# Activation of queries and keys: ScalarE's max(x, 0) and GpSimd's bounded exponential, added on GpSimd

## The chip, the core and the metric

The program runs on one core of one Trainium2 chip. The core has five engines with a queue of instructions each: TensorE (PE; its weight loads are PEld), VectorE (DVE), ScalarE (ACT), GpSimd (POOL) and SyncE (SP, which here only issues DMAs). They run side by side and wait for each other by semaphores. SBUF is the working memory, PSUM the eight banks into which matmuls write; GpSimd is given nothing from PSUM in this program. The metric is the device time of one execution in microseconds, as the median of the runs.

## The reference

An input x of 16 batches, 512 positions, 128 channels goes through an attention layer and a layer of experts. Each is wrapped as x = x + layernorm(f(layernorm(x))). The attention, cut to what the change touches:

```
qkv = x @ w_qkv.T + b_qkv                # 16 heads of width 8
q = elu(q) + 1.0                         # x > 0: x + 1, else exp(x)
k = elu(k) + 1.0
q = rope(q); k = rope(k)                 # pairs of channels turned by sin, cos
attn = softmax(q @ k.T * scale) @ v      # per batch and head, 512 x 512 scores
out = attn + depthwise convolution of v along the positions
```

elu(x) + 1 can be written max(x + 1, min(exp(x), 1)), or max(x, 0) + min(exp(x), 1); both give the same function.

## The kernel before

The attention stage is one loop over iterations t = -3 to 15, written out by hand: each engine has its own list of instructions, and the order in the lists is the order of execution. In iteration t the loop works on several batches at once. On batch t it computes the transposed scores (TensorE, tile psST), their exponentials (ScalarE, PR, line 974) and the weighted values (TensorE, psPV). On batch t+1 it computes the scores (TensorE, psS) whose row maxima VectorE takes (MX, line 1075); the maxima are needed for the exponentials one iteration later. Batch t+2 is prepared: its projections and everything that makes queries and keys of them. Batch t+3 is loaded and normalised. Behind it, batches t-1, t-2 and t-5 get their output normalisation, the gate (in even iterations from 4 on) and the scatter of rows to the experts (from iteration 5 on).

An iteration has 16 slots (s) of four tiles (j). In each tile position TensorE issues one psST matmul and one psS matmul, so that the two streams move together. psST has two banks: a psST matmul waits until the PR exponential two tiles earlier has read its bank. psS has three banks, freed by MX. After the matmuls of a slot comes at most one other job of TensorE, in one of two further banks (psM): in slot 1 the projection of the queries, in slot 2 that of the keys, in slots 3 and 4 transposes. ScalarE and VectorE have jobs of their own between tiles at fixed (s, j).

The steps that the change touches, for queries (w = 0) and keys (w = 1):

- ScalarE, end of slots 1 and 2 (line 906): EXQ = exp(projection + bias), read from psM.
- GpSimd, `floor` (line 1144): EXQ = min(EXQ, 1), in place.
- VectorE, `elu`, at the end of slots 2 and 3 (line 1002): EL = max(projection + (bias + 1), EXQ), read from psM and SBUF. It raises `qk_elu`, which frees the psM bank, lets SP turn the channel pairs (`turn`, a DMA of EL to RES) and lets GpSimd start.
- GpSimd, later in its list: ROT = EL * COS (line 1170), RES = RES * SIN (line 1173), ROT = ROT + RES (line 1176). Between `floor` and these stand the reciprocal root (lines 402, 406) and the normalisation (XN, line 446) of batch t-2 and, from iteration 5 on, four indirect scatters (line 465).
- ScalarE, end of slots 7 and 8 (line 914): PT = copy of ROT; then the remaining parts of a three-term split in bfloat16 (lines 1182, 918, 1185), stored and reloaded by SP for the scores of the next iteration.

After the attention comes the experts' stage, about a third of the time, which shares no instruction with the change.

Of the kernel before, what the change touches and what calls it, by code (L numbers as in the profile page):

```python
# [10 lines left out]
ALU = mybir.AluOpType  # L11
# [457 lines left out]
def attention(nc, ends, x_in, wqkvT, chan, ones, rope_cos, rope_sin, ident, numbers, count, gate_wT, gate_b,  # L469
# [4 lines left out]
    with es:  # L474
# [57 lines left out]
        qk_min = [sem(f"qk_min{w}") for w in range(2)]  # L532
        qk_elu = [sem(f"qk_elu{w}") for w in range(2)]
# [33 lines left out]
        def misc_bank(use):  # L567
# [4 lines left out]
        READER = {"xT": (2, xT_ready, 1, 1), "mT1": (0, mT_ready, 2, 2), "q": (2, qk_elu[0], 1, 1),  # L572
                  "O23": (-1, o_norm, 2, 2), "k": (2, qk_elu[1], 1, 1), "lepeT": (-1, y_ready, 1, 1),
# [294 lines left out]
        def _(act):  # L868
# [18 lines left out]
            def extra(t, s):  # L887
# [13 lines left out]
                if s in (1, 2) and prep.live:  # L901
                    w = s - 1
                    act.wait_ge(qk_psum[w], prep.done(1, 1))
                    if due(before := prep.done(1, 0)):
                        act.wait_ge(qk_elu[w], before)
                    nc.scalar.activation(EXQ[:, w, :], misc_bank("qk"[w])[:], ACT.Exp,
                                         bias=CHAN[:, w:w + 1]).then_inc(qk_exp[w], 1)
                if s in (7, 8) and prep.live:
# [74 lines left out]
        def _(dve):  # L983
# [11 lines left out]
            def elu(b, w):  # L995
                dve.wait_ge(qk_min[w], b.done(1, 1))

                if due(before := b.done(1, 0)):
                    dve.wait_ge(rot_cos[w], before)
                if due(before := b.done(1, 0)):  # L1000
                    dve.wait_ge(turned[w], 32 * before)
                nc.vector.scalar_tensor_tensor(out=EL[:, w, :], in0=misc_bank("qk"[w])[:], scalar=BP1[:, w:w + 1],
                                               in1=EXQ[:, w, :], op0=ALU.add, op1=ALU.max).then_inc(qk_elu[w], 1)

            def extra(t, s, j):

                nxt, prep, prev, far = t + 1, t + 2, t + (-1), t + 3
                if s in (2, 3) and j == 3 and prep.live:
                    elu(prep, s - 2)
# [12 lines left out]
                if s == 4 and j == 1 and far.live:  # L1022
                    dve.wait_ge(x_loaded[far.par], far.done_par(16))
                    for qc in range(QC):
                        last = nc.vector.bn_stats(ST0[:, qc, :], X[:, far.number() * QC + qc, :])
                    last.then_inc(stats0, 1)
                if s == 5 and j == 1 and far.live:
                    dve.wait_ge(stats0, far.done(1, 1))

# [56 lines left out]
        def _(pool):  # L1086
# [54 lines left out]
            def floor(b, w):  # L1141

                pool.wait_ge(qk_exp[w], b.done(1, 1))
                nc.gpsimd.tensor_scalar(EXQ[:, w, :], EXQ[:, w, :], 1.0, -BIG, ALU.min, ALU.max).then_inc(qk_min[w], 1)

# [966 lines left out]
```

## Time and profile before

| | |
|---|---|
| median of 3 runs | 1271.33 us (1270.02 to 1273.74) |
| profiled execution | 1273.93 us, span of its instructions 1272.1 us |
| busy, PE / DVE / ACT / POOL | 84% / 84% / 73% / 67% of the span |
| granted TensorE clock, mean | 0.962 of full speed |
| MX (line 1075) | 1024 instructions, 646.6 us |
| PR (line 974) from psST | 986 instructions, 535.6 us |

The span is the time from the first to the last instruction of one profiled execution. Busy times are sums over stages with different limits, so a share of 84% does not yet say that an engine sets the end. "Idle before" is the time for which an engine stood still ahead of an instruction, and the releaser is what ended it. An instruction's time in the trace runs until its result is out; the next of the same engine often starts some 0.1 us earlier.

### The profile page before, as it was taken

What the parts mean: (1) busy time and instruction counts of PE and PEld (TensorE: products, weight loads), DVE (VectorE), ACT (ScalarE), POOL (GpSimd) and SP (SyncE); (2) the same over time, 40 slices, a digit from 0 to 9 for tenths busy, and PEclk for the clock granted to TensorE, in tenths of its full rate; (3) what the DMA queues carried; (4) which work ended last, traced back from release to release, by engine and by line L of the source; (5) the groups of instructions that cost most, each with busy time, mean ns of one, the idle gap of its engine ahead of it and who ended that gap; (6) DMA issues with size and microseconds to landing.
All of it is one profiled execution on the core that took longest, in us unless ns stands there. A gap on an engine that the chain in (4) does not pass through costs nothing. (4 is left out here: it accounts for less than half of the span.)

```text
span 1272.1 us, 21832 instructions
## 1 busy us (share of the span) xinstructions
PE 1067.6 (84%) x6376; PEld 449.2 (35%) x6376; DVE 1073.5 (84%) x2448; ACT 934.6 (73%) x1736; POOL 857.0 (67%) x1136
## 2 busy tenths in 40 slices
PE   1498989999999999999999999898899999887800
PEld 0122222222322222222222222222677788666500
DVE  2498899999999999999999999972787888899843
ACT  1127888888888888788788878788689898677612
POOL 5445466676688787788788878554466645888675
PEclk9999999999999999999999999998899999999955
DMA  2553332432423334324233233203134644445322
GB/s 67 121 139 111 97 83 66 113 86 64 116 78 103 92 104 109 93 79 127 66 110 99 84 94 96 60 19 120 40 96 148 207 136 144 128 145 151 99 64 79
DMA packets 108982, 128.19 MB, mean 101 GB/s; under 512 B 14224, under 2 KB 81844, under 8 KB 108596
## 3 DMA queue, kind: packets, MB, share of 16 engines
q1 hardware_dynamic: 98848, 105.94, 29.5%
q0 software_dynamic: 8192, 16.79, 4.7%
q10 hardware_dynamic: 1824, 4.06, 0.9%
q8 instruction: 52, 0.85, 0.3%
q14 instruction: 66, 0.54, 0.1%
HBM read 58.85 MB, written 59.51 MB: 93 GB/s over the span
## 5 line engine op out<-in xcount | busy, mean ns | idle before, releaser
L1075 DVE TENSOR_REDUCE MX<-psS 128x1 f32<-128x512 f32 x1024 | 646.6, 678 | 66.4 <-PE psS L762 64.2
L974 ACT ACTIVATE PR<-psST 128x512 f32<-128x512 f32 x986 | 535.6, 599 | 128.5 <-PE psST L750 126.3
L762 PE MATMUL psS<-KS,QS 48*128 48x512 bf16 x1024 | 371.9, 401 | 40.3 <-DMA KS<-scratch_parts 23.4
L750 PE MATMUL psST<-QS,KS 51*128 51x512 bf16 x986 | 338.9, 387 | 42.5 <-ACT PR L974 26.4
L776 PE MATMUL psPV<-PR,V 128*32 128x512 f32 x2048 | 276.2, 611 | 5.8 <-ACT PR L974 1.0
L750 PEld LDWEIGHTS psST<-QS,KS 51*128 51x128 bf16 x986 | 78.5, 93 | 401.0 <-ACT PR L974 368.9
L1967 POOL DMA_INDIRECT SHARED<-scratch_y,FROM x128 | 131.7, 1029 | 43.6 <-issue 36.2
L465 POOL DMA_INDIRECT scratch_x<-XN,POSI x128 | 130.6, 1020 | 36.2 <-issue 32.8
L762 PEld LDWEIGHTS psS<-KS,QS 48*128 48x128 bf16 x1024 | 87.1, 93 | 103.0 <-DVE MX L1075 71.8
L1505 PE MATMUL psH<-XH,WS 128*128 128x512 f32 x164 | 73.4, 448 | 2.0 <-ACT A L1606 1.6
L776 PEld LDWEIGHTS psPV<-PR,V 128*32 128x32 f32 x2048 | 40.9, 108 | 77.0 <-issue 63.9
L1606 ACT ACTIVATE A<-psH,DS 128x512 f32<-128x512 f32 x92 | 63.3, 688 | 5.9 <-PE psH L1507 1.5
L1185 POOL TENSOR_TENSOR PT<-RES,PT 128x512 bf16<-128x512 f32 x32 | 37.0, 1160 | 43.0 <-ACT PT L918 43.0
L1507 PE MATMUL psH<-XH,WS 128*128 128x512 f32 x164 | 65.5, 399 | 0.0
L1506 PE MATMUL psH<-XL,WS 128*128 128x512 f32 x164 | 65.3, 398 | 0.0
L1926 POOL TENSOR_SCALAR L<-L 128x512 f32<-128x512 f32 x33 | 21.3, 645 | 52.7 <-DVE L L1722 51.6
L1525 PE MATMUL psY<-DS,HA 128*128 128x128 f32 x368 | 50.8, 282 | 5.5 <-DVE HA L1738 5.2
L1113 POOL TENSOR_SCALAR MP<-MX 128x32 bf16<-128x32 f32 x32 | 7.0, 219 | 71.3 <-DVE MX L1075 71.3
L446 POOL TENSOR_SCALAR XN<-X,MV,RS 128x128 f32<-128x128 f32 x64 | 51.5, 813 | 1.8
L1525 PEld LDWEIGHTS psY<-DS,HA 128*128 128x128 f32 x368 | 47.8, 194 | 14.0 <-DVE HA L1738 11.5
L406 POOL TENSOR_TENSOR RS<-VE,NHALF 128x4 f32<-128x4 f32 x48 | 49.7, 1035 | 4.0
L1192 POOL TENSOR_SCALAR XN<-X,MV,RS 128x128 f32<-128x128 f32 x64 | 50.2, 794 | 1.8
(213 smaller groups left out, 1906.2 us busy)
## 6 DMA issues: line engine op xcount, KB each, us to landing
scratch_parts<-PT SPq DMA_DIRECT2D x192, 128.0 KB, 2.4
QS<-scratch_parts SPq DMA_DIRECT2D x64, 192.0 KB, 3.3
KS<-scratch_parts SPq DMA_DIRECT2D x64, 192.0 KB, 4.2
XR<-scratch_x SPq DMA_DIRECT2D x46, 256.0 KB, 2.8
scratch_y<-YR SPq DMA_DIRECT2D x46, 256.0 KB, 2.0
RES<-EL SPq DMA_DIRECT2D x64, 128.0 KB, 2.0
scratch_x<-ZERO SPq DMA_DIRECT2D x18, 256.0 KB, 2.3
X<-in_x SPq DMA_DIRECT2D x16, 256.0 KB, 4.8
```

The costliest lines, as they stand in the source:

```text
L465: self.nc.gpsimd.indirect_dma_start(self.XG[int(b.c >= SPAN)][:, :], bass.IndirectOffsetOnAxis(ap=at, axis=0), self.XN2[:, b.c % 4, qc, :] ...
L750: nc.tensor.matmul(bank(st_banks(t), k)[:], KS[t.par][rows, h // 2, kc * P:(kc + 1) * P], QS[t.par][rows, h // 2, :], start=True, stop=Tru ...
L762: nc.tensor.matmul(bank(psS, k)[:], QS[b.par][rows, h // 2, qc * P:(qc + 1) * P], KS[b.par][rows, h // 2, :], start=True, stop=True).then_ ...
L776: last = nc.tensor.matmul(psPV[VW * j:VW * j + VW, :], V[b.par][:, kc, HG * g + j, :], PR[:, s % 2, j, :], start=(kc == 0 and g % 2 == 0), ...
L974: nc.scalar.activation(PR[:, s % 2, HEAD_AT[j], :], bank(st_banks(t), k)[:], ACT.Exp, scale=SCALE).then_inc(st_exp, 1)
L1075: nc.vector.tensor_reduce(out=MX[:, qc, h:h + 1], in_=bank(psS, k)[:], axis=AX.X, op=ALU.max).then_inc(s_max, 1)
L1505: nc.tensor.matmul(ps[:], matrix(p, 0, m, gl), XH[:, p % 2, :], start=True, stop=False)
L1506: nc.tensor.matmul(ps[:], matrix(p, 0, m, gl), XL[:, p % 2, :], start=False, stop=False)
L1507: nc.tensor.matmul(ps[:], matrix(p, 1, m, gl), XH[:, p % 2, :], start=False, stop=True).then_inc(h3_psum if m else h1_psum, 1)
L1525: last = nc.tensor.matmul(psY[:, q * P:(q + 1) * P], HA[:, p % HA_BUFS, q * P:(q + 1) * P], down_rows(p)[:, 0:C], start=routed(p), stop=ro ...
L1606: nc.scalar.activation(A1[:, p % 2, gl, :], hidden_bank(4 * p + 2 * gl)[:], ACT.Identity, bias=bias(p, 0, gl)).then_inc(a1_ready, 1)
L1967: nc.gpsimd.indirect_dma_start(GOT[:, b % G_BUFS, k, qc, :], None, YG[st][:, :], bass.IndirectOffsetOnAxis(ap=FROM[:, k, b * QC + qc:b * Q ...
```

## The change

ScalarE computes, right after each EXQ, a Relu of the same bank with the same bias into EL (`qk_linear`). GpSimd, after its minimum in `floor`, adds EXQ to EL in place and raises `qk_elu`. VectorE's `elu` is gone. The psM bank is now freed by ScalarE's Relu, the waits that protect EL from being overwritten go to ScalarE, and VectorE gets two waits of its own for what the removed ones had implied.

```
-        READER = {..., "q": (2, qk_elu[0], 1, 1), ..., "k": (2, qk_elu[1], 1, 1), ...
+        READER = {..., "q": (2, qk_linear[0], 1, 1), ..., "k": (2, qk_linear[1], 1, 1), ...
...
                     nc.scalar.activation(EXQ[:, w, :], misc_bank("qk"[w])[:], ACT.Exp,
                                          bias=CHAN[:, w:w + 1]).then_inc(qk_exp[w], 1)
+                    if due(before := prep.done(1, 0)):
+                        act.wait_ge(rot_cos[w], before)
+                        act.wait_ge(turned[w], 32 * before)
+                    nc.scalar.activation(EL[:, w, :], misc_bank("qk"[w])[:], ACT.Relu,
+                                         bias=CHAN[:, w:w + 1]).then_inc(qk_linear[w], 1)
...
-            def elu(b, w):
-                dve.wait_ge(qk_min[w], b.done(1, 1))
...
-                nc.vector.scalar_tensor_tensor(out=EL[:, w, :], in0=misc_bank("qk"[w])[:], scalar=BP1[:, w:w + 1],
-                                               in1=EXQ[:, w, :], op0=ALU.add, op1=ALU.max).then_inc(qk_elu[w], 1)
...
-                if s in (2, 3) and j == 3 and prep.live:
-                    elu(prep, s - 2)
...
                     dve.wait_ge(x_loaded[far.par], far.done_par(16))
+                    if due(before := far.done(1, 0)):
+                        dve.wait_ge(aggr0, before)
...
                     dve.wait_ge(stats0, far.done(1, 1))
+                    if due(before := far.done(1, 0)):
+                        dve.wait_ge(xn_ready, before)
...
                 nc.gpsimd.tensor_scalar(EXQ[:, w, :], EXQ[:, w, :], 1.0, -BIG, ALU.min, ALU.max).then_inc(qk_min[w], 1)
+                pool.wait_ge(qk_min[w], b.done(1, 1))
+                pool.wait_ge(qk_linear[w], b.done(1, 1))
+                nc.gpsimd.tensor_tensor(EL[:, w, :], EL[:, w, :], EXQ[:, w, :], ALU.add).then_inc(qk_elu[w], 1)
```

The order on three engines, in iteration 6. Line numbers behind the edit differ by a few between the two kernels. First ScalarE from slot 0 to slot 4, before (XT is the turned input of batch t+2, PR the exponentials of the scores, MT the copy of the transposed maxima):

```order
L898 ACTIVATE XT<-psM 128x512
L974 ACTIVATE PR<-psST 128x512 x4
L906 ACTIVATE EXQ<-psM,CHAN 128x512
L974 ACTIVATE PR<-psST 128x512 x4
L906 ACTIVATE EXQ<-psM,CHAN 128x512
L974 ACTIVATE PR<-psST 128x512 x4
```

and the same place in the changed kernel:

```order
L899 ACTIVATE XT<-psM 128x512
L980 ACTIVATE PR<-psST 128x512 x4
L907 ACTIVATE EXQ<-psM,CHAN 128x512
L912 ACTIVATE EL<-psM,CHAN 128x512
L980 ACTIVATE PR<-psST 128x512 x4
L907 ACTIVATE EXQ<-psM,CHAN 128x512
L912 ACTIVATE EL<-psM,CHAN 128x512
L980 ACTIVATE PR<-psST 128x512 x4
```

Each Relu (EL) stands between an EXQ and the first PR of the next slot; no other load of a function table stands in the list.

GpSimd from the minimum to the rotation's sum of the queries, before:

```order
L1144 TENSOR_SCALAR EXQ<-EXQ 128x512
L402 TENSOR_SCALAR VE<-MV 128x4
L406 TENSOR_TENSOR RS<-VE,NHALF 128x4
L1144 TENSOR_SCALAR EXQ<-EXQ 128x512
L446 TENSOR_SCALAR XN<-X,MV,RS 128x128 x4
L465 DMA scratch_x<-XN,POSI 45568x128 x4
L1170 TENSOR_TENSOR ROT<-EL,COS 128x512 x2
L1173 TENSOR_TENSOR RES<-RES,SIN 128x512
L1176 TENSOR_TENSOR ROT<-ROT,RES 128x512
```

and after:

```order
L1142 TENSOR_SCALAR EXQ<-EXQ 128x512
L1145 TENSOR_TENSOR EL<-EL,EXQ 128x512
L402 TENSOR_SCALAR VE<-MV 128x4
L406 TENSOR_TENSOR RS<-VE,NHALF 128x4
L1142 TENSOR_SCALAR EXQ<-EXQ 128x512
L1145 TENSOR_TENSOR EL<-EL,EXQ 128x512
L446 TENSOR_SCALAR XN<-X,MV,RS 128x128 x4
L465 DMA scratch_x<-XN,POSI 45568x128 x4
L1171 TENSOR_TENSOR ROT<-EL,COS 128x512 x2
L1174 TENSOR_TENSOR RES<-RES,SIN 128x512
L1177 TENSOR_TENSOR ROT<-ROT,RES 128x512
```

Two additions now stand ahead of the normalisation (XN), the scatters (scratch_x) and the rotation (ROT).

VectorE in slots 1 to 4, before (GE belongs to the gate, MV and ST to layer norms):

```order
L331 TENSOR_TENSOR GE<-LG,GM 128x64
L1075 TENSOR_REDUCE MX<-psS 128x1 x2
L302 BN_AGGR MV<-ST 128x2 x4
L1075 TENSOR_REDUCE MX<-psS 128x1 x2
L1002 SCALAR_TENSOR_TENSOR EL<-psM,BP,EXQ 128x512
L1075 TENSOR_REDUCE MX<-psS 128x1 x4
L1002 SCALAR_TENSOR_TENSOR EL<-psM,BP,EXQ 128x512
L1075 TENSOR_REDUCE MX<-psS 128x1 x2
L1025 BN_STATS ST<-X 128x6 x4
```

and after:

```order
L331 TENSOR_TENSOR GE<-LG,GM 128x64
L1073 TENSOR_REDUCE MX<-psS 128x1 x2
L302 BN_AGGR MV<-ST 128x2 x4
L1073 TENSOR_REDUCE MX<-psS 128x1 x8
L1021 BN_STATS ST<-X 128x6 x4
```

Eight MX now stand in a row where two elu divided them.

## Rows read from the trace of the kernel before

**Rows 1.** Windows, iterations 2 and 6: stretch, length, busy us (x instructions) per engine.

```profile
192.62:242.06 49.44, 46.08 (x304) 13.33 (x303) 45.88 (x99) 41.52 (x81) 32.87 (x48) 1.00 0.33 83
...
392.55:444.89 52.34, 48.34 (x313) 14.25 (x311) 50.72 (x117) 41.87 (x82) 42.10 (x58) 1.00 0.34 94
```

**Rows 2.** Groups by line up to 900 us: busy, mean ns | idle before.

```profile
L1002 DVE SCALAR_TENSOR_TENSOR EL<-psM,BP,EXQ 128x512 f32<-128x512 f32 x32 | 23.6, 737 | 12.7 <-POOL EXQ L1144 12.7
```

**Rows 3.** Timeline, ScalarE, iteration 6: start, length in us [idle before <-releaser].

```profile
398.67 0.69 ACT L906 ACTIVATE EXQ<-psM,CHAN 128x512 f32<-128x512 f32 x1 [0.40 <-PE psM L843]
399.26 1.07 ACT L974 ACTIVATE PR<-psST 128x512 f32<-128x512 f32 x2
...
401.87 0.69 ACT L906 ACTIVATE EXQ<-psM,CHAN 128x512 f32<-128x512 f32 x1 [0.26 <-PE psM L843]
```

**Rows 4.** Timeline, TensorE, iteration 6, between the two EXQ of rows 3.

```profile
400.39 0.39 PE L750 MATMUL psST<-QS,KS 51*128 51x512 bf16 x1
...
400.71 1.12 PE L843 MATMUL psM<-XT,WQKV 128*128 128x512 f32 x2
```

**Rows 5.** Timeline, VectorE, iteration 6, end of slot 3.

```profile
405.25 0.73 DVE L1002 SCALAR_TENSOR_TENSOR EL<-psM,BP,EXQ 128x512 f32<-128x512 f32 x1
405.91 1.27 DVE L1075 TENSOR_REDUCE MX<-psS 128x1 f32<-128x512 f32 x2
```

**Rows 6.** Timelines, iteration 2, slots 5 to 8: GpSimd, ScalarE, VectorE.

```profile
210.72 1.26 POOL L1176 TENSOR_TENSOR ROT<-ROT,RES 128x512 f32<-128x512 f32 x1
...
210.43 2.16 ACT L974 ACTIVATE PR<-psST 128x512 f32<-128x512 f32 x4 [0.95 <-PE psST L750]
213.31 2.16 ACT L974 ACTIVATE PR<-psST 128x512 f32<-128x512 f32 x4 [0.72 <-PE psST L750]
...
217.23 0.63 ACT L914 ACTIVATE PT<-ROT 128x512 bf16<-128x512 f32 x1
...
219.18 2.48 DVE L1075 TENSOR_REDUCE MX<-psS 128x1 f32<-128x512 f32 x4 [0.35 <-PE psS L762]
```

**Rows 7.** Timeline, GpSimd, iteration 5, from the first minimum to the sum.

```profile
350.09 0.61 POOL L1144 TENSOR_SCALAR EXQ<-EXQ 128x512 f32<-128x512 f32 x1 [1.15 <-ACT EXQ L906]
351.81 0.20 POOL L402 TENSOR_SCALAR VE<-MV 128x4 f32<-128x4 f32 x1 [1.10 <-DVE MV L302]
...
353.29 0.62 POOL L1144 TENSOR_SCALAR EXQ<-EXQ 128x512 f32<-128x512 f32 x1 [0.18 <-ACT EXQ L906]
354.01 3.14 POOL L446 TENSOR_SCALAR XN<-X,MV,RS 128x128 f32<-128x128 f32 x4
...
366.29 1.26 POOL L1176 TENSOR_TENSOR ROT<-ROT,RES 128x512 f32<-128x512 f32 x1
```

**Rows 8.** Timelines, iteration 5, slots 7 and 8: ScalarE, VectorE.

```profile
367.65 0.63 ACT L914 ACTIVATE PT<-ROT 128x512 bf16<-128x512 f32 x1
...
369.66 2.48 DVE L1075 TENSOR_REDUCE MX<-psS 128x1 f32<-128x512 f32 x4 [0.28 <-PE psS L762]
```

**Rows 9.** Timelines, iteration 6, slots 7 and 8: GpSimd, ScalarE, VectorE.

```profile
416.21 1.26 POOL L1176 TENSOR_TENSOR ROT<-ROT,RES 128x512 f32<-128x512 f32 x1
...
417.50 0.63 ACT L914 ACTIVATE PT<-ROT 128x512 bf16<-128x512 f32 x1
...
419.43 1.87 DVE L1075 TENSOR_REDUCE MX<-psS 128x1 f32<-128x512 f32 x3
```

**Rows 10.** Timelines, the first batch before the loop is full: GpSimd, TensorE.

```profile
22.73 0.61 POOL L1144 TENSOR_SCALAR EXQ<-EXQ 128x512 f32<-128x512 f32 x1 [6.15 <-ACT EXQ L906]
...
25.14 2.50 POOL L1170 TENSOR_TENSOR ROT<-EL,COS 128x512 f32<-128x512 f32 x2
...
47.07 1.03 PE L762 MATMUL psS<-KS,QS 48*128 48x512 bf16 x3 [23.44 <-DMA KS<-scratch_parts]
```

**Rows 11.** Timelines, iteration 6, slot 1: GpSimd, VectorE.

```profile
398.27 1.27 POOL L1139 TENSOR_TENSOR SHARED<-SHARED,TAP 128x512 f32<-128x512 f32 x1
...
398.72 0.91 DVE L331 TENSOR_TENSOR GE<-LG,GM 128x64 f32<-128x64 f32 x1
```

More of the change, by code:

```diff
@@ L532, in attention @@
         qk_min = [sem(f"qk_min{w}") for w in range(2)]
+        qk_linear = [sem(f"qk_linear{w}") for w in range(2)]
         qk_elu = [sem(f"qk_elu{w}") for w in range(2)]
@@ L568, in misc_bank @@
             return psM[MISC.index(use) % 2]
-        READER = {"xT": (2, xT_ready, 1, 1), "mT1": (0, mT_ready, 2, 2), "q": (2, qk_elu[0], 1, 1),
-                  "O23": (-1, o_norm, 2, 2), "k": (2, qk_elu[1], 1, 1), "lepeT": (-1, y_ready, 1, 1),
+        READER = {"xT": (2, xT_ready, 1, 1), "mT1": (0, mT_ready, 2, 2), "q": (2, qk_linear[0], 1, 1),
+                  "O23": (-1, o_norm, 2, 2), "k": (2, qk_linear[1], 1, 1), "lepeT": (-1, y_ready, 1, 1),
                   "mT0": (1, mT_ready, 2, 1), "O01": (0, o_norm, 2, 1), "V": (1, v_ready, 1, 1),
@@ L993, in _ @@
             dve.wait_ge(ones_set, 1)
-            def elu(b, w):
-                dve.wait_ge(qk_min[w], b.done(1, 1))
[L998 to L1001, printed above, removed]
-                nc.vector.scalar_tensor_tensor(out=EL[:, w, :], in0=misc_bank("qk"[w])[:], scalar=BP1[:, w:w + 1],
-                                               in1=EXQ[:, w, :], op0=ALU.add, op1=ALU.max).then_inc(qk_elu[w], 1)
             def extra(t, s, j):
                 nxt, prep, prev, far = t + 1, t + 2, t + (-1), t + 3
-                if s in (2, 3) and j == 3 and prep.live:
-                    elu(prep, s - 2)
                 if s == 5 and j == 3 and prev.live:
```

## The prediction

> **What bounds the kernel now.** Read first the busy time by stage: it says which engine is nearly full, and in which kind of iteration. An iteration of the attention loop works on batch t, with 16 slots of 4 tiles. The first row of [rows 1] is iteration 2, without routing work: VectorE is busy 45.88 of 49.44 us. The second is iteration 6, with the gate's small operations: 50.72 of 52.34 us. So VectorE is nearly the bound in the even iterations from 4 on; in the others about 3.5 us are idle. GpSimd goes from 32.87 to 42.10 us, since from iteration 5 on it also issues the scatters.
>
> A share does not tell what an edit is worth, so the timelines around the edited instructions come next: of ScalarE and TensorE in slots 1 to 3 [rows 3, 4], of VectorE there [rows 5], and then forward to where GpSimd hands the rotated projections back to ScalarE in slot 7 [rows 7 to 9]. The reader is to look for two things there. Between the first and the second EXQ of a pair, ScalarE and TensorE run as one closed chain. And ROT's sum ends only 0.1 us before ScalarE's copy of it starts.
>
> **The change part by part.** *VectorE loses the elu*, 32 x 737 ns [rows 2]. In its stream one costs 0.66 us: the next MX starts 405.91 - 405.25 after it [rows 5]. Two in each of the 14 iterations 0 to 13 make 18.5 us, the most that can be gained there.
>
> *ScalarE gains a Relu behind each EXQ.* The trace has no Relu. The nearest row is the EXQ itself, from the same bank with the same bias: 0.69 us, with the next instruction 0.59 us after its start [rows 3]. I take 0.59. Free is the lower end (ScalarE is idle 0.40 us before an EXQ), 0.69 the upper. What lies behind it on ScalarE is the next slot's PR, and for that TensorE waits. The chain of one slot, from rows 3 and 4: EXQ 398.67, then two PR from 399.26 to 400.33, then the psST matmul at 400.39, for which the second PR has to free a bank, then the projection at 400.71, then the next EXQ at 401.87. Nowhere is there a gap over 0.1 us, although every engine shows idle time nearby. A Relu between EXQ and PR makes each of the two passes 0.6 us longer: TensorE and ScalarE come 1.2 us later into slot 3.
>
> What of this is left by slot 4? In iteration 6 the second EXQ comes at 402.47, PR of slot 3 at 403.65; its second PR ends at 404.73, the fourth score tile is written at about 405.2 (matmul 0.39), and MX of slot 4 can start at about 405.8. Before it starts at 405.91 [rows 5]. So VectorE's 1.32 us turn into a wait for TensorE, and the gain in slots 2 and 3 is near 0.
>
> *Iterations 0 to 3.* VectorE has no backlog to cover the 1.2 us. In iteration 2 ScalarE waits 0.95 us in slot 5, where slot 6 shows 0.72 [rows 6]; only the difference, 0.2, can be won back, and in slot 8 MX waits 0.35 us for TensorE already. So 1.0 us each, 4.0 for four; the ends are 0.4 (VectorE's own delay at slot 4) and 1.2. Iteration 4 has the gate and VectorE lags; I take 0.4.
>
> *GpSimd gains an addition behind each minimum.* The nearest row is its own addition of the same shape and type, 1.26 us [rows 7, 9]; VectorE's 0.74 for the elu [rows 2] is the other end. Nothing is moved to another queue, but everything behind it on GpSimd waits: the second normalisation, four scatters, and both rotations. Iteration 5, from rows 7: minimum 350.09 to 350.70, addition 350.8 to 352.1. The idle 1.10 us before VE cover most of this first one: VE starts 0.35 late. The second minimum needs the second EXQ, which is 0.6 late by the first Relu, so it starts at 353.9 instead of 353.29; the addition ends at 355.9, and XN starts at 356.0 instead of 354.01. GpSimd then has no wait up to ROT's sum, so this ends at 369.5 instead of 367.55, while ScalarE's copy started at 367.65 [rows 8]. ScalarE stalls 1.9 us in slot 7.
>
> What is late next? After the copy (0.63 less 0.1 of overlap, as between the rows of rows 3) comes the first PR of slot 8 (0.6), then a psST matmul and the score tile issued with it (about 0.5): MX can go on at 371.15 instead of 369.66, and that MX waited for TensorE before as well [rows 8]. So 1.5 us for an iteration like this. There are five (5, 7, 9, 11, 13): 7.5; the ends are 0.6 (GpSimd's delay hidden, the Relus' 1.2 less 0.6 of wait) and 1.96 each. In iteration 6 the copy waits on the sum just as closely (417.47 to 417.50), but VectorE lags: its first MX of slot 8 starts at 419.43, the third about 1.2 later at 420.6 [rows 9]. With a copy at 419.4 the tile comes at 421.0, so 0.4 us; four such (6, 8, 10, 12) make 1.7, the ends 0 and 1.9 each. In iterations 0 to 4 GpSimd's delay is hidden: in iteration 2, without scatters, the sum is done at 211.98 and its copy starts at 217.23 [rows 6].
>
> *Fill and end.* Before the loop nothing hides GpSimd. The first minimum starts at 22.73 and takes 0.61, the rotation starts at 25.14 [rows 10]. With two minima and two additions back to back, 0.61 + 1.26 twice and some 0.1 between them, it starts at 26.9: 1.7 us later. TensorE's first scores at 47.07 wait for the data of this chain [rows 10], so 1.7 are paid (ends 0.5 and 2.6). In iteration -1 VectorE alone saves an elu, 0.66; I take -0.5. The last two iterations and the experts' stage do not change. The two waits added on VectorE name results of the iteration before and cost nothing. In SP's queue the loads behind the turning DMAs wait for a later slot anyway.
>
> The GpSimd addition may also hold VectorE. The row: GE, 64 elements, takes 0.91 us on VectorE and ends at 399.63, just after GpSimd's addition from 398.27 to 399.54 [rows 11]. The Trainium skill, GPSIMD Engine Reference, section Specifications, says that GpSimd's SBUF interfaces are shared with VectorE, with contention for VectorE's instructions with two SBUF inputs; the trace agrees with the 0.91 us. By that rule the sum stays what it is as long as no instruction of this kind meets an addition that it did not meet before. The new additions of iteration 6 come, worked out as for iteration 5, at about 400.3 to 401.6 and 404.0 to 405.2; VectorE then has MX and BN_AGGR, as the order shows, each with one input, so I add nothing.
>
> **Sum.** 1.7 - 0.5 + 4.0 + 0.4 + 7.5 + 1.7 = 14.8 us. The profiled execution took 1273.9 us (span 1272.1 and 1.8 around it) and would take 1288.7. It is 2.6 us over the median of the runs, 1271.3, from which I predict 1286.
>
> **The rivals.** (1) *VectorE is the bound and is relieved.* If TensorE and ScalarE have over 0.6 us of reserve in each of slots 1 and 2, the elus' 18.5 us come back, less 1.7 in the fill: about 1254.5. For it: VectorE is the fullest engine in iteration 6 [rows 1], and it shows no wait in slots 2 and 3 there [rows 5]. Against it: the closed chain of rows 3 and 4. It decides from the point at which the PR behind the Relu is not the one that frees TensorE's bank. 0.08, with half of that gain counted too.
> (2) *Everything is hidden but the fill.* ScalarE's idle time takes the Relus, VectorE's backlog the stalls in slot 7: 1.7 to 3 us, 1273. For it: ScalarE is idle 7.9 us in iteration 2 and 10.5 in iteration 6 [rows 1]. Against: the 0.1 us in rows 8. 0.13.
> (3) *GpSimd becomes the engine that sets the pace.* Then each iteration from 5 to 13 pays both additions, 2 x 1.36 with the 0.1 ahead of each: 24.5, with 4.4 in iterations 0 to 4 and 1.2 at the start 30.1 us: 1301. For it: GpSimd is behind ScalarE in slot 7. Against: it is idle for 52.34 - 42.10 = 10.2 us of iteration 6 [rows 1], so a delay need not go on into the next iteration. 0.11.
> Forecast: 0.68.
>
> **How the numbers follow.** About 0.3% (3.8 us) is what a measurement can tell from no change. Faster, under 1267.5, is rival 1: 0.08. Within: rival 2, less a little that lands over 1275, and the lowest end of the forecast: 0.13. Slower: the rest, 0.79. The forecast's own range, with its terms at their ends not all at once, is 1278 to 1294 (low: 0.4 in iterations 0 to 3 and 0.6 in the five odd ones; high: 1.96 and 1.9 in some). Eight in ten needs a part of rivals 2 and 3: 1274 to 1297. All 32 Relus and additions on the path would be 62 us; nothing on the page supports that.
>
> **What would show it.** Right: in the new trace the wait of ScalarE's copy PT<-ROT on GpSimd, paid almost only in the fill now, comes to some 1.5 to 2 us in each of iterations 5 to 13; EXQ to EXQ takes 3.8 us instead of 3.20; VectorE waits for TensorE in slot 3; iterations 0 to 3 are 1 us longer, odd ones from 5 about 1.5, even ones about 0.4; the first MX comes 1.7 us later. Wrong: EXQ to EXQ stays under 3.5 us, or that copy shows no wait, or the even iterations get shorter by about 1 us. A Relu much over 0.69 or an addition much off 1.27 us breaks the prices themselves.

## The result and the profile after

The changed kernel takes 1290.52 us (median of 6 runs, 1289.01 to 1293.5), the kernel before 1273.31 in the same session: 17.2 us more by the medians, and a ratio of the runs of 1.0141 (95% interval 1.0125 to 1.0158). The profiled execution took 1290.16 us, its span 1288.4.

The windows come first again, here iterations 2, 5, 6 and 7 (stretch, length, busy us and instructions of PE, PEld, DVE, ACT, POOL, granted clock, DMA share, GB/s):

```profile
193.35:243.10 49.75, 45.81 (x304) 13.16 (x303) 44.70 (x96) 42.66 (x83) 35.47 (x50) 1.00 0.33 82
344.90:395.58 50.68, 45.59 (x304) 13.13 (x302) 45.64 (x101) 42.86 (x83) 42.20 (x56) 1.00 0.35 96
395.58:448.79 53.21, 48.10 (x313) 14.05 (x311) 48.60 (x116) 43.13 (x84) 44.50 (x60) 0.97 0.33 92
448.79:501.07 52.28, 47.07 (x304) 13.26 (x302) 47.03 (x101) 42.87 (x83) 42.89 (x58) 0.97 0.35 103
```

Beside [rows 1], iteration 6 has lost 2.12 us of VectorE's work (50.72 to 48.60) and is 0.9 us longer. And the clock, 1.00 in both rows of before, is 0.97 from iteration 6 on. Iteration 7 was 49.62 us before and is 52.28.

The groups of the three edited instructions, and of the two waits to look at (busy, mean ns | idle before it and what ended it):

```profile
L1073 DVE TENSOR_REDUCE MX<-psS 128x1 f32<-128x512 f32 x1024 | 647.5, 680 | 111.5 <-PE psS L763 109.1
...
L1145 POOL TENSOR_TENSOR EL<-EL,EXQ 128x512 f32<-128x512 f32 x32 | 40.5, 1266 | 2.7
...
L912 ACT ACTIVATE EL<-psM,CHAN 128x512 f32<-128x512 f32 x32 | 21.8, 681 | 0.0
...
L920 ACT ACTIVATE PT<-ROT 128x512 bf16<-128x512 f32 x32 | 20.2, 633 | 34.1 <-POOL ROT L1177 34.1
```

The prices are as taken: addition 1266 ns, Relu 681 ns in its row. ScalarE's copy PT<-ROT now waits 34.1 us for GpSimd in all, where it was 17.6 before (both include some 17 us of the fill). ScalarE in slots 1 to 3 of iteration 6, the place of [rows 3]:

```profile
401.71 0.69 ACT L907 ACTIVATE EXQ<-psM,CHAN 128x512 f32<-128x512 f32 x1 [0.40 <-PE psM L844]
402.30 0.68 ACT L912 ACTIVATE EL<-psM,CHAN 128x512 f32<-128x512 f32 x1
402.87 2.16 ACT L980 ACTIVATE PR<-psST 128x512 f32<-128x512 f32 x4
405.49 0.69 ACT L907 ACTIVATE EXQ<-psM,CHAN 128x512 f32<-128x512 f32 x1 [0.46 <-PE psM L844]
```

EXQ to EXQ is 405.49 - 401.71 = 3.78 us, where it was 3.20. A Relu costs ScalarE 402.87 - 402.30 = 0.57. VectorE has free time there now and can't use it (same iteration, slot 3):

```profile
405.84 1.29 DVE L1073 TENSOR_REDUCE MX<-psS 128x1 f32<-128x512 f32 x2 [0.52 <-PE psS L763]
407.76 2.48 DVE L1073 TENSOR_REDUCE MX<-psS 128x1 f32<-128x512 f32 x4 [0.63 <-PE psS L763]
```

Now slots 7 to 9 of iteration 7, GpSimd, then ScalarE, then TensorE:

```profile
474.18 1.27 POOL L1177 TENSOR_TENSOR ROT<-ROT,RES 128x512 f32<-128x512 f32 x1
...
475.48 0.63 ACT L920 ACTIVATE PT<-ROT 128x512 bf16<-128x512 f32 x1 [1.99 <-POOL ROT L1177]
...
473.87 1.06 PE L777 MATMUL psPV<-PR,V 128*32 128x512 f32 x8
476.65 0.39 PE L751 MATMUL psST<-QS,KS 51*128 51x512 bf16 x1 [1.72 <-ACT PR L980]
...
478.70 1.94 PE L777 MATMUL psPV<-PR,V 128*32 128x512 f32 x8
480.57 0.60 PE L751 MATMUL psST<-QS,KS 51*128 51x512 bf16 x1
```

The sum ends at 475.45, the copy waits 1.99 us for it, and TensorE stands idle 1.72 us behind the copy. What follows was not in the forecast: the same eight matmuls of L777 take 1.94 instead of 1.06 us, a score matmul 0.60 instead of 0.39. The windows say why (columns as above):

```profile
476.00:479.00 3.00, 2.20 (x16) 1.00 (x20) 1.78 (x3) 3.00 (x7) 2.57 (x5) 0.94 0.38 98
479.00:482.40 3.40, 3.40 (x20) 0.61 (x12) 2.54 (x5) 2.33 (x6) 2.76 (x5) 0.55 0.53 144
482.40:485.00 2.60, 2.60 (x22) 0.90 (x20) 2.60 (x8) 2.30 (x5) 1.16 (x1) 1.00 0.28 71
```

The granted clock is 0.55 in the middle stretch, that is, mostly at the lower of its two levels, 1.2 instead of 2.4 GHz. It falls so at this place in all eight iterations from 6 to 13, where TensorE stands idle 1.53 to 1.74 us behind the copy; in iteration 5, with 1.20 us, it does not. Before, it fell twice in the attention loop, in iterations 10 and 12, with no idle time of TensorE over 0.55 us there.

Where the 17 us are, by the length of the iterations (from its first MX to the next iteration's, profiled executions):

| stretch | before | after | difference | forecast |
|---|---|---|---|---|
| up to the first MX | 47.71 | 49.13 | +1.42 | +1.7 |
| iteration -1 | 46.01 | 45.35 | -0.66 | -0.5 |
| iterations 0 to 3 | 197.48 | 198.08 | +0.6 | +4.0 |
| iteration 4 | 52.03 | 52.34 | +0.3 | +0.4 |
| 5, 7, 9, 11, 13 | 246.66 | 260.78 | +14.1 | +7.5 |
| 6, 8, 10, 12 | 210.63 | 212.91 | +2.3 | +1.7 |
| iteration 14 and the experts | 471.6 | 469.8 | -1.8 | 0 |

The last row is no effect: the experts' stage, which no kernel here touches, took 420.5 to 424.0 us in the twelve profiles below.

### The profile page after: what moved, and what is told of

Same layout as the page of the kernel before. It is cut to its first block and busy times, and to the rows that moved or that the text cites. A ratio compares the mean times of both kernels' runs of the same rounds, so it can differ in the third digit from the quotient of the medians.

```text
span 1288.4 us, 21911 instructions
## 1 busy us (share of the span) xinstructions
PE 1062.7 (82%) x6376; PEld 442.5 (34%) x6376; DVE 1055.1 (82%) x2416; ACT 954.0 (74%) x1768; POOL 895.9 (70%) x1168
## 5 line engine op out<-in xcount | busy, mean ns | idle before, releaser
L751 PE MATMUL psST<-QS,KS 51*128 51x512 bf16 x986 | 347.5, 391 | 70.1 <-ACT PR L980 50.4
L777 PE MATMUL psPV<-PR,V 128*32 128x512 f32 x2048 | 279.4, 618 | 5.6 <-ACT PR L980 1.0
L777 PEld LDWEIGHTS psPV<-PR,V 128*32 128x32 f32 x2048 | 41.1, 109 | 78.6 <-issue 64.5
L1186 POOL TENSOR_TENSOR PT<-RES,PT 128x512 bf16<-128x512 f32 x32 | 37.1, 1161 | 40.9 <-ACT PT L924 40.9
L1193 POOL TENSOR_SCALAR XN<-X,MV,RS 128x128 f32<-128x128 f32 x64 | 50.2, 794 | 1.8
```

Of the source, the lines that this page charges most:

```text
L751: nc.tensor.matmul(bank(st_banks(t), k)[:], KS[t.par][rows, h // 2, kc * P:(kc + 1) * P], QS[t.par][rows, h // 2, :], start=True, stop=Tru ...
L777: last = nc.tensor.matmul(psPV[VW * j:VW * j + VW, :], V[b.par][:, kc, HG * g + j, :], PR[:, s % 2, j, :], start=(kc == 0 and g % 2 == 0), ...
```

## The experiments

Theory A, the forecast: the Relu lengthens a closed chain, so VectorE's relief turns into a wait, and GpSimd's additions make ScalarE wait in slot 7. Theory B, formed on the trace after: that wait brings the halved clock, and this is the part that was missed. The rivals: VectorE's elu was worth nothing anyway; ScalarE and GpSimd had room, and something else is late. Differences below are to the kernel before as timed in the same session (1272.1 to 1272.6 us).

**The two halves added to the kernel before.** First only the Relu, into a spare tile:

```diff
                                          bias=CHAN[:, w:w + 1]).then_inc(qk_exp[w], 1)
...
+                    nc.scalar.activation(LIN[:], misc_bank("qk"[w])[:], ACT.Relu,
+                                         bias=CHAN[:, w:w + 1]).then_inc(qk_linear[w], 1)
...
             def elu(b, w):
                 dve.wait_ge(qk_min[w], b.done(1, 1))
+                dve.wait_ge(qk_linear[w], b.done(1, 1))
```

> The kernel before with one addition: behind each EXQ (the exponential of a projection) ScalarE also computes the Relu of the same projection into a spare tile that nobody reads, at the place of the changed kernel. VectorE keeps its elu, which here also waits for that Relu. So this is the first half of the change without VectorE's relief and without GpSimd's additions. Theory (the Relu lies in the closed chain EXQ, PR, PR, psST, projection, next EXQ): EXQ to EXQ goes from 3.20 to about 3.8 us as in the changed kernel, some 0.4 to 1.0 us come to each of the 14 iterations 0 to 13, and the time is 1279 to 1287 us beside 1273.3 before; no wait of some 1.5 us of the copy of ROT in slot 7, and no more halved-clock stretches than before. Rival (ScalarE has idle time for it in slots 2 to 5, 30% of its span): plus 0 to 2 us, EXQ to EXQ stays near 3.2 us, 1273 to 1275 us.

Measured: 1281.34 us, +8.8 (ratio 1.0072, 1.0055 to 1.0089). EXQ to EXQ is 3.77 to 3.78 us, the copy doesn't wait, and the clock doesn't fall in iterations 1 to 14. Slot 3 takes 3.78 us in iterations 0 to 4 where it took 3.20. The chain stands.

Then only the addition:

```diff
 nc.gpsimd.tensor_scalar(EXQ[:, w, :], EXQ[:, w, :], 1.0, -BIG, ALU.min, ALU.max).then_inc(qk_min[w], 1)
...
+nc.gpsimd.tensor_tensor(SUM[:], SUM[:], EXQ[:, w, :], ALU.add).then_inc(qk_sum[w], 1)
```

> The kernel before with one addition: behind each minimum GpSimd also adds EXQ to a spare tile that nobody reads (128x512 f32, as the changed kernel's addition, 1.27 us there). ScalarE has no Relu, VectorE keeps its elu. Theory (the additions push GpSimd's rotation back by 1.9 us or more, and ScalarE's copy of ROT in slot 7 waits for it): the copy waits 1 to 2 us in iterations 5 to 13, EXQ to EXQ stays at 3.20 us, the halved-clock stretches of 3.41 us behind the wait appear in most iterations from 6 to 13, and the time is 1281 to 1288 us. Rival A (GpSimd, 67% busy before, has room for it): plus 0 to 2 us. Rival B (the waits come, the clock doesn't fall): plus 4 to 8 us, 1277 to 1281.

Measured: 1282.08 us, +9.5 (1.0066 to 1.0101). The copy waits 0.8 to 1.66 us in iterations 5 to 13, and EXQ to EXQ is 3.20 to 3.34, as the theory has it. But the clock fell in two iterations only, 8 and 13, so that point missed; iteration 6, with the wait below, kept 1.00. This is ScalarE's wait and not TensorE's: TensorE was late there too, held by VectorE's MX, and stood still 0.64 us at most (1.53 us in the changed kernel's iteration 6).

```profile
422.03 0.63 ACT L917 ACTIVATE PT<-ROT 128x512 bf16<-128x512 f32 x1 [1.66 <-POOL ROT L1184]
```

**What the relief is worth.** The kernel before without the elu, nothing in its place:

```diff
-                if s in (2, 3) and j == 3 and prep.live:
-                    elu(prep, s - 2)
...
-nc.gpsimd.tensor_scalar(EXQ[:, w, :], EXQ[:, w, :], 1.0, -BIG, ALU.min, ALU.max).then_inc(qk_min[w], 1)
+nc.gpsimd.tensor_scalar(EL[:, w, :], EXQ[:, w, :], 1.0, -BIG, ALU.min, ALU.max).then_inc(qk_elu[w], 1)
```

> The kernel before without VectorE's elu (14 x 2 x some 0.66 us in the iterations 0 to 13), and nothing in its place: EL is the bounded exponential alone, so max(x, 0) and its addition are left out and the output isn't the reference's. It bounds what VectorE's relief is worth when ScalarE and GpSimd get nothing more to do. Theory (slots 2 and 3 are bounded by the chain EXQ, PR, PR, psST, projection, EXQ, with 3.20 us from one EXQ to the next, and not by VectorE): slot 2 goes from 3.40 to 3.2 us, slot 3 from 3.20 to 2.4 to 3.1, some 0.2 to 0.9 us an iteration, 3 to 12 us in all: 1261 to 1270 us. Rival (VectorE bounds there, 1.32 us an iteration): 1254 us. The other rival, nothing at all: 1272.

Measured: 1257.63 us, -14.5 (0.9873 to 0.9906). My figure of 3 to 12 was too low: iterations 0 to 4 gain the 0.6 us that the chain lets through, but the even ones from 6 on gain 2.1 to 2.7, since VectorE's backlog there is worked off in later slots (slot 8 of iteration 6 goes from 3.49 to 2.66). The chain itself does stay at 3.20 us, in iteration 2:

```profile
197.32 0.69 ACT L906 ACTIVATE EXQ<-psM,CHAN 128x512 f32<-128x512 f32 x1 [0.40 <-PE psM L843]
...
200.52 0.69 ACT L906 ACTIVATE EXQ<-psM,CHAN 128x512 f32<-128x512 f32 x1 [0.26 <-PE psM L843]
```

So the relief is worth something (and by itself it makes the copy wait 0.58 to 1.08 us in iterations 5 to 13, since ScalarE comes there sooner), and the three parts by themselves come to -14.5 + 8.8 + 9.5 = +3.8, not +17.2. The rest arises where they meet. Two kernels take the pairs.

**The relief with one half each.** Without the additions:

```diff
-                nc.gpsimd.tensor_scalar(EXQ[:, w, :], EXQ[:, w, :], 1.0, -BIG, ALU.min, ALU.max).then_inc(qk_min[w], 1)
-                pool.wait_ge(qk_min[w], b.done(1, 1))
                 pool.wait_ge(qk_linear[w], b.done(1, 1))
-                nc.gpsimd.tensor_tensor(EL[:, w, :], EL[:, w, :], EXQ[:, w, :], ALU.add).then_inc(qk_elu[w], 1)
+                nc.gpsimd.tensor_scalar(EXQ[:, w, :], EXQ[:, w, :], 1.0, -BIG, ALU.min, ALU.max).then_inc(qk_elu[w], 1)
```

> The changed kernel without GpSimd's additions: EL stays the Relu alone, the minimum is still computed, so min(exp, 1) is left out of the sum and the output isn't the reference's. What is left of the change is VectorE's relief and ScalarE's Relu in its place. Theory (the Relu's longer chain, EXQ to EXQ 3.78 us, takes back all that the relief gave, the waits in slot 7 and the halved clock are the additions' alone): iterations 0 to 4 as in the changed kernel (0.3 us over before), the copy of ROT waits under 0.3 us, no halved clock in slots 8 and 9, odd iterations 49.4, even ones 51.9 us: 1269 to 1274 us, as before the change. Rival A (the longer chain alone makes slot 7 wait): 1278 us or more. Rival B (the relief, worth 14.5 us without Relu and additions, still pays here beside the Relu's 8.8): 1264 to 1268 us.

Measured: 1273.12 us, ratio 1.0004 (0.999 to 1.0018). The Relu takes back all that the relief gave, and the clock holds. One point missed: the copy still waits 0.71 to 1.21 us, not under 0.3. As in the kernel without the elu, ScalarE comes there sooner than before. Without the Relu:

```diff
-                    nc.scalar.activation(EL[:, w, :], misc_bank("qk"[w])[:], ACT.Relu,
-                                         bias=CHAN[:, w:w + 1]).then_inc(qk_linear[w], 1)
...
-                nc.gpsimd.tensor_tensor(EL[:, w, :], EL[:, w, :], EXQ[:, w, :], ALU.add).then_inc(qk_elu[w], 1)
+                nc.gpsimd.tensor_tensor(EL[:, w, :], EXQ[:, w, :], EXQ[:, w, :], ALU.add).then_inc(qk_elu[w], 1)
```

> The changed kernel without ScalarE's Relu: GpSimd adds EXQ to itself in place of EL, so max(x, 0) is left out and the output isn't the reference's. What is left of the change is VectorE's relief and GpSimd's additions. Theory (GpSimd's rotation comes 2 us later against a TensorE and a ScalarE that come sooner, so the copy of ROT waits longer than beside the elu, 1.5 to 3 us in iterations 5 to 13, and the clock falls there in most of them): EXQ to EXQ 3.20 us, 14 to 22 us over the kernel that only leaves out the elu (1257.6): 1272 to 1280 us, so that the additions alone eat the whole relief. Rival (the additions cost what they cost beside the elu, 9.5 us): 1265 to 1269 us, few halved-clock stretches.

Measured: 1282.31 us, +10.0 (1.0046 to 1.0108), 24.5 over the kernel without the elu and over the 1272 to 1280 forecast. The copy waits 1.60 to 2.13 us, and the clock fell in seven of the nine iterations:

```profile
389.39:442.69 53.30, 49.18 (x313) 14.31 (x311) 48.71 (x116) 41.84 (x82) 43.99 (x60) 0.94 0.34 92
548.00:597.86 49.86, 45.32 (x304) 13.13 (x302) 45.68 (x102) 41.69 (x81) 42.70 (x58) 1.00 0.36 97
```

Additions that cost 9.5 us beside the elu cost 24.5 without it: there the copy waits longer (beside the elu 0.8 to 1.66 us), and the clock falls seven times instead of two. How the 15 us divide between these was not tested.

**The halved clock.** The changed kernel, TensorE given matmuls in its idle 1.72 us:

```diff
                                 values(t, s - 1)
+                            if s == 8 and 5 <= t.c < 14:
+                                misc_freed(pe, t, "lepeT")
+                                for _ in range(7):
+                                    nc.tensor.matmul(misc_bank("lepeT")[:], KS[t.par][0:ROWS_ALL, HALF // 2, 0:P],
+                                                     QS[t.par][0:ROWS_ALL, HALF // 2, :], start=True, stop=True)
```

> The changed kernel with 7 matmuls of 128x512 bf16 more on TensorE (about 1.5 us in all) in slot 8 of iterations 5 to 13, behind the values' matmuls, whose result nobody reads: they lie in the 1.72 us in which TensorE waits for ScalarE there. ScalarE's wait for GpSimd stays. Theory (the granted clock falls to half because TensorE stood idle there): the granted clock stays at 1.00 in slots 8 and 9, the values' group takes 1.07 instead of 1.94 us, slot 9 of the odd iterations comes from about 4.0 back to 3.1 us, and the time is 1281 to 1285 us. Rival (the clock falls for another reason, or its fall is covered): no gain, 1289 to 1292 us, or more if the added matmuls come in the way.

Measured: 1281.83 us, +9.3 where the changed kernel has +17.2, with 1.7 us more work in each of these iterations. ScalarE's wait is what it was; the clock is 1.00 in iterations 5 to 13. The same place in iteration 7, ScalarE, then TensorE:

```profile
475.45 0.63 ACT L925 ACTIVATE PT<-ROT 128x512 bf16<-128x512 f32 x1 [1.98 <-POOL ROT L1182]
...
474.85 1.68 PE L865 MATMUL psM<-QS,KS 51*128 51x512 bf16 x7
476.62 0.39 PE L751 MATMUL psST<-QS,KS 51*128 51x512 bf16 x1
...
478.67 1.06 PE L777 MATMUL psPV<-PR,V 128*32 128x512 f32 x8
479.67 0.39 PE L751 MATMUL psST<-QS,KS 51*128 51x512 bf16 x1
```

The next psST starts at 476.62, as without the added matmuls (476.65), and from there on everything runs at full clock. Theory B holds, and about half of the loss is the clock: 7.9 of the 17.2 us by the medians, and 10.1 us by the length of iterations 6 to 13 in the two profiles.

**GpSimd's order.** The scatter that stands ahead of the rotation is moved behind the residuals (L1183, GpSimd's first subtractions of the three-term split; the third parts, L1186, are its second ones):

```diff
-                if out.live:
-                    ends.scatter(pool, out, 0)
...
                         nc.gpsimd.tensor_tensor(RES[:, w, :], ROT[:, w, :], PT[:, w, 0, :], ALU.subtract).then_inc(resid[w], 1)
+                if out.live:
+                    ends.scatter(pool, out, 0)
...
```

> The changed kernel with one move on GpSimd: the scatter of four tiles (L465, 4 x 0.96 us, 465.37 to 470.3 in iteration 7) stands behind the residuals L1183 instead of ahead of the rotation's sums. Nothing is left out. Theory (the late sums L1177 make ScalarE wait 1.5 to 2.0 us in iterations 5 to 13, and that wait brings the halved clock): both go, iterations 5 to 13 come back to within 0.3 to 0.6 us of before, 11 to 14 us of the 17.2 are won: 1276 to 1280 us. Rival (the sums aren't the cause, or the scatter only puts off the third parts L1186 and what waits on them by the same 5 us): 1288 to 1293 us, with a new wait behind L1186.

Measured: 1289.08 us, +16.5: no gain in sum, and two opposite effects. The copy waits nowhere in iterations 0 to 13 and the odd iterations are back at 49.4 us. The even ones go to 56.6 to 56.9. There VectorE is held, and this is not the wait that the rival named (iteration 6: VectorE, then GpSimd):

```profile
430.49 2.76 DVE L342 TENSOR_TENSOR CAND<-CAND,TAB 128x64 f32<-128x64 f32 x1
...
429.89 0.95 POOL L465 DMA_INDIRECT scratch_x<-XN,POSI  x1 [0.30 <-issue]
430.87 2.28 POOL L1187 TENSOR_TENSOR PT<-RES,PT 128x512 bf16<-128x512 f32 x2
```

L342, a step of the gate's ranking, has 64 elements and two inputs in SBUF; in the changed kernel it takes 0.21 us. Here it ends 0.1 us after the second of two GpSimd subtractions in a row. In the changed kernel GpSimd waits for ScalarE's copies between these (1.72 us in iteration 6). The clock then fell as well, in each of the four even iterations. Then the same move in the odd iterations alone:

```diff
-                if out.live:
+                if out.live and t.c % 2 == 0:
                     ends.scatter(pool, out, 0)
...
+                if out.live and t.c % 2 == 1:
+                    ends.scatter(pool, out, 0)
...
```

> The changed kernel with the first scatter (L465, four tiles) behind the residuals in the odd iterations alone; the even ones keep it ahead of the rotation. Nothing is left out. The kernel with the late scatter in all iterations had its odd iterations back at 49.4 us (52.3 to 53.3 in the changed kernel) and its even ones at 56.6 (53.2), where VectorE's L342 ran 2.76 instead of 0.21 us beside two third parts of GpSimd in a row. Theory (in odd iterations the late sums alone are the cause; the even ones' loss is VectorE held by GpSimd, which has nothing to do with the odd ones): odd iterations 49.4, even ones as in the changed kernel at 53.2, 13 to 14 us won: 1275 to 1278 us. Rival (the scatter's place in one iteration pays in the next): even iterations grow by 1 us or more, 1281 us or above.

Measured: 1284.64 us, +12.5, over the 1275 to 1278 forecast. The odd iterations are at 49.4, but the even ones went to 54.7 to 55.6, and their copy waits 3.15 us: the odd iteration hands GpSimd over later (its first minimum starts 9.18 us into iteration 6, in the changed kernel 7.10). The rival had this right, though not its size. So the iterations can't be set one by one here. Then the first scatter right ahead of the second one, in all iterations:

```diff
                 if out.live:
+                    ends.scatter(pool, out, 0)
+                if out.live:
                     ends.scatter(pool, out, 1)
```

> The changed kernel with the first scatter of each iteration put right ahead of the second one, behind the third parts L1186 and the normalising of XN, so that eight tiles are scattered in a row. Nothing is left out. Theory (as in the kernel with the scatter behind the residuals, but here the third parts keep ScalarE's copies between them, so that VectorE's L342 isn't held by two in a row): no wait of ScalarE's copy in slot 7, no halved clock in slots 8 and 9, odd iterations 49.4 us, even ones 52.0 to 52.6, 14 to 18 us won on the changed kernel: 1272 to 1277 us. Rival (GpSimd has no room at the iteration's end: eight scatters push the second additions of X and the split of the maxima into the next iteration): a new wait on the maxima's split in slot 1 or 2, 1282 us or more.

Measured: 1274.97 us, +2.9 (1.0008 to 1.0031), with the clock at 1.00 in iterations 5 to 13: 14.3 of the 17.2 us won back by one move. The copy still waits some 0.8 us in the even iterations from 6 on, where none was forecast. What is left over is partly the rival's: X's addition on GpSimd is late, and VectorE waits for it in slot 1, which takes 5.46 to 5.64 us in the even iterations instead of 4.12.

```profile
402.18 0.87 DVE L294 BATCH_NORM_STATS2 ST<-X 128x6 f32<-128x128 f32 x4 [2.07 <-POOL X L436]
```

**The Relu out of the chain.** As the last one, and the Relu behind the second PR of the next slot:

```diff
...
                                                  scale=SCALE).then_inc(st_exp, 1)
+                        if j == 1 and s in (2, 3) and (t + 2).live:
+                            linear(t + 2, s - 2)
```

> The changed kernel with two moves: the first scatter right ahead of the second one, and ScalarE's Relu of a projection behind the second PR of the next slot instead of right behind its EXQ. Nothing is left out. Theory (the closed chain EXQ, PR, PR, psST, projection, EXQ is what the Relu lengthened; behind the two PRs it lies outside that chain): EXQ to EXQ goes from 3.78 back to about 3.2 us, slot 2 from 3.78 to 3.2 to 3.4, 0.3 to 0.6 us an iteration over 14 iterations on top of what the scatter's move gives, 4 to 8 us less than that kernel: about 1266 to 1271 us, under the kernel before. Rival (ScalarE has no free 0.6 us in slots 2 and 3 wherever the Relu stands): the same time as with the scatter's move alone, within 2 us.

Measured: 1269.87 us, -2.2 (0.9967 to 0.999). ScalarE in iteration 2, with as many instructions as in the changed kernel:

```profile
199.01 0.69 ACT L907 ACTIVATE EXQ<-psM,CHAN 128x512 f32<-128x512 f32 x1 [0.40 <-PE psM L844]
199.59 1.07 ACT L982 ACTIVATE PR<-psST 128x512 f32<-128x512 f32 x2
200.54 0.70 ACT L957 ACTIVATE EL<-psM,CHAN 128x512 f32<-128x512 f32 x1
201.11 1.10 ACT L982 ACTIVATE PR<-psST 128x512 f32<-128x512 f32 x2
202.21 0.69 ACT L907 ACTIVATE EXQ<-psM,CHAN 128x512 f32<-128x512 f32 x1
```

In iterations 0 to 5 EXQ to EXQ is 3.20 us again, slot 2 goes from 3.78 to 3.20 (in iteration 5 from 3.65 to 3.06), and iterations 1 to 5 are 0.7 us shorter each. From iteration 6 on, where slot 1 is as long as without the move (5.46 to 5.63 us in even iterations), nothing is gained.

**Two places for the scatter's second half.** Two of its four tiles stay ahead of the rotation, and the Relu stands behind the second PR as in the kernel before this. In one kernel the other two go to the second scatter:

```diff
-                    ends.scatter(pool, out, 0)
+                    ends.scatter(pool, out, 0, (0, 1))
...
                 if out.live:
+                    ends.scatter(pool, out, 0, (2, 3))
+                if out.live:
                     ends.scatter(pool, out, 1)
```

> The changed kernel with the Relu behind the second PR of the next slot (as in the kernel that came to 1269.9) and the first scatter halved: two of its four tiles stay ahead of the rotation, two go right ahead of the second scatter. Nothing is left out. Theory (2.5 us earlier sums are enough for the copy in slot 7, and only 2.5 instead of 5 us are pushed to the iteration's end, so slot 1 of the even iterations comes from 5.46 back towards 4.1 us): 1262 to 1268 us. Rival (GpSimd as a whole has no room in iterations 5 to 13, its work only moves between the waits): 1269 to 1272 us.

Measured: 1274.93 us, +2.6 (1.0004 to 1.0033): the theory fell. In the even iterations the copy waits 2.28 us, more than the changed kernel's 1.80, and the clock fell in six iterations. GpSimd comes late into them: its first minimum starts 9.57 us into iteration 6 instead of 7.10. In the other kernel they go one ahead of each third part, where GpSimd waited for ScalarE:

```diff
                     for w in range(2):
+                        if out.live:
+                            ends.scatter(pool, out, 0, (2 + w,))
                         pool.wait_ge(part2[w], prep.done(1, 1))
...
```

> As the kernel with the halved first scatter, but its last two tiles stand one ahead of each third part L1186, where GpSimd waited 1.21 and 1.72 us for ScalarE in iteration 6 of the changed kernel. Nothing is left out. Theory (the tiles of 1.28 us fill these waits, and nothing is pushed to the iteration's end): slot 7's wait under 0.3 us, slot 1 of the even iterations at 4.1, no halved clock: 1260 to 1267 us. Rival (the third parts come closer together and VectorE's L342 is held by them, as with the whole scatter there): L342 above 1.2 us in the even iterations, 1270 us or more.

Measured: 1258.46 us, -13.9 (0.9869 to 0.9909), the fastest kernel with the whole computation: 1.1% under the kernel before and 2.5% under the changed one, and a little under the 1260 to 1267 forecast. GpSimd in iteration 6, first in the changed kernel, then in this one:

```profile
430.04 1.16 POOL L1186 TENSOR_TENSOR PT<-RES,PT 128x512 bf16<-128x512 f32 x1 [1.21 <-ACT PT L924]
432.92 1.17 POOL L1186 TENSOR_TENSOR PT<-RES,PT 128x512 bf16<-128x512 f32 x1 [1.72 <-ACT PT L924]
...
422.90 1.01 POOL L465 DMA_INDIRECT scratch_x<-XN,POSI  x1 [0.15 <-DVE CAND L340]
423.93 1.17 POOL L1192 TENSOR_TENSOR PT<-RES,PT 128x512 bf16<-128x512 f32 x1
425.27 0.99 POOL L465 DMA_INDIRECT scratch_x<-XN,POSI  x1 [0.17 <-issue]
426.29 1.17 POOL L1192 TENSOR_TENSOR PT<-RES,PT 128x512 bf16<-128x512 f32 x1
```

The waits of 1.21 and 1.72 us ahead of these third parts are gone. The copy's wait is 0.05 to 0.76 us (0.3 forecast at most), the clock 1.00, slot 1 of the even iterations 3.60, and L342 stays at 0.21 in its place in slot 10. The odd iterations take 48.7 to 48.9 us and the even ones 50.1 to 50.2, beside 48.7 to 49.6 and 52.3 to 53.0 in the kernel before. What VectorE was relieved of is now had almost in full: 1258.5 beside the 1257.6 of the kernel that lost the elu and computed neither the Relu nor the addition.

## Why the prediction was right or wrong, step by step

*The chain, right.* EXQ to EXQ came to 3.78 for the 3.8 forecast; VectorE's 1.32 us in slots 2 and 3 went into a wait for TensorE, 1.15 us in slot 3 of iteration 6. The pair of kernels without and with the moved Relu (iterations 1 to 5, 0.7 us each) shows that its place did this, not its length on ScalarE.

*Iterations 0 to 3, the step that failed: "only the difference, 0.2, can be won back".* Forecast +1.0 each, measured -0.3, then +0.3 three times. I took the 0.72 us of slot 6 in [rows 6] as the least that ScalarE waits in a slot. In the same place of the changed kernel, slot 5 of iteration 2:

```profile
211.54 2.16 ACT L980 ACTIVATE PR<-psST 128x512 f32<-128x512 f32 x4 [0.38 <-PE psST L751]
```

0.57 of the 0.95 us was won back. In all, ScalarE came 1.15 us late into slot 3; 0.19 went in that slot, 0.57 in slot 5 and 0.07 in slot 7, and 0.31 was left. A wait in another slot is no floor for this one. (Iteration 0 moved by a microsecond between profiles of kernels that are alike there, so its -0.3 says little.)

*The wait in slot 7, right in place and size; its price in odd iterations mis-sized.* Forecast 1.9 us of wait, measured 1.46 in iteration 5 and 1.80 to 2.00 in 6 to 13. The price is the second step that failed. Forecast 7.5 us in five odd iterations, measured 14.1. With TensorE kept busy the same five are 8.8 over before, so the mechanism by itself was near its term, and some 5 us more was the clock, a step that the prediction did not have: it followed the wait to TensorE's next matmul and there took everything to go on at the old speed.

*Even iterations: near in sum, by the wrong way.* Forecast +1.7, measured +2.3. But with the clock held they are 2.4 us under before (0.3 each in 6 and 8, 0.9 in 10 and 12, where before lost some time to its own two falls). VectorE's backlog did shrink there, for which the prediction counted nothing, and the clock took more than that away (4.7 us).

*"VectorE then has MX and BN_AGGR": right for iteration 6, wrong for the odd ones from 7 on.* There an addition meets a cast of the ranking (iteration 7: VectorE, GpSimd):

```profile
456.77 0.86 DVE L395 CAST POSI<-POS 128x16 uint32<-128x16 f32 x1
...
456.34 1.26 POOL L1145 TENSOR_TENSOR EL<-EL,EXQ 128x512 f32<-128x512 f32 x1
```

The cast takes 0.16 us in iteration 7 of before. Slot 1 there grew by 0.27 us and slot 3 shrank by 0.54, so it cost nothing that can be seen. The cast reads one tile, so the condition that the prediction went by, two inputs in SBUF, was too narrow: an instruction with one input was held as well. The place to look was all iterations with ranking, not one.

*The fill, near in size, its source not shown:* +1.42 for 1.7. The prediction put all of it on the additions; but the kernel with the Relu and without additions also started 1.0 us later than before, and the one with additions and without the Relu 1.1. Five profiles with the same fill lie between 49.13 and 49.87 us, so how the two share it can't be told.

*The sum.* 16.3 us between the two profiled executions for the 14.8 forecast, 1290.5 for 1286. Two terms off in opposite directions, 3.4 us too much in iterations 0 to 3 and 6.6 too little in the odd ones, and neither was seen for what it is. That the sum came so near is in part luck.

*The rivals.* That VectorE is the bound and its relief comes through fell for this kernel. It had more in it than its 0.08 shows, though: the relief is worth 14.5 us alone and is had once the Relu and the scatter stand elsewhere. That all is hidden but the fill fell; so did the pace set by GpSimd over whole iterations, which would be 1301. But the order of GpSimd's list and the Relu's place are all that parts the six reordered kernels, from 1258.5 to 1289.1 us.

What stays open: which waits of TensorE bring the clock down. In slots 6 to 9 of iterations 5 to 13, every idle time of TensorE of 1.49 to 1.77 us (19 in all the profiles) came with a fall; those of 1.20 to 1.38 us did in some iterations and not in others (1.33 us did and 1.34 did not, in the same kernel); and the two falls in the kernel before came with none over 0.55 us. So the length of one idle time does not settle it. And why the copy waits 2.28 us in the kernel that gives half of the scatter to the second one was read from its trace, not tested.

## What to carry to other kernels

Look for where a moved instruction stands in a closed chain before its length: the same Relu left the 3.20 us from EXQ to EXQ as they were behind the second PR, and added 0.6 us a pass ahead of the first. When a wait for a slower engine is foreseen, follow it to TensorE and ask for the price of the slow matmuls behind it, which here was about half of the whole loss. On an in-order engine, work that nobody waits for soon belongs where that engine waits anyway: two scatter tiles of 1.3 us in the gaps, instead of at the iteration's end, made 16.5 us, a part of which is the clock that fell in six iterations there.

## What the runs showed of the hardware

*TensorE's clock falls in the middle of a busy loop.* TensorE is 82% busy in the changed kernel, and yet an idle time of 1.53 to 1.74 us came with the lower level in each of eight iterations, at 1.1 to 1.2 us apiece (2.1 in iteration 11) by the difference to the kernel that filled it. The Trainium skill, TensorE: Matmul & The Clock Gate, section "HAM oscillation — how this bites in real kernels", tells of a loop that falls back to the lower clock anew in every round, because TensorE waits in every round; the trace agrees, here with a wait for ScalarE and not for a transfer. Filling that time with matmuls that nobody reads paid: 1281.8 for 1290.5 us. In six of the profiles the clock was also at the lower level from about 27 to about 100 us, and iteration -1 took its 45.3 to 46.0 us all the same: in that iteration the lower clock cost nothing that can be seen.

*A VectorE instruction of 0.2 us is held until GpSimd's instruction ends, and through two of them in a row.* L342 took 0.21 us alone and 0.7 to 0.9, 1.14 or 2.76 us beside a tensor_tensor of GpSimd, and then ended some 0.1 us after that. The Trainium skill, SBUF — State Buffer, section "SBUF: two separate sides", says that the pair of ports that the two share is a lock which one has for a whole instruction while the other waits, where VectorE has two inputs in SBUF; the trace agrees in the cases up to 1.14 us, and where L342 began 0.13 us ahead of such an instruction, in iteration 6 of the kernel before, it took its 0.21 us. In the last case the VectorE instruction waited for two of GpSimd's in a row, 2.76 us, so the price isn't bounded by one instruction. By the records it began 0.38 us ahead of the first of them, while the issue of the last scatter tile ran on GpSimd (429.89 to 430.84); as starts on GpSimd are rough, who had the ports in that piece isn't settled.
